# Linear attention in a fused graph layer: weights applied once to a running sum, biases folded into weights, normalising on ScalarE, the attention product in plain float32

## The chip, the core and the metric

The kernel runs on one core of a Trainium2 chip. Times are device microseconds (us) of one execution. All data are float32.

## The reference

A layer over 6250 nodes with 256 features and 106250 edges with 256 features, in three parts. Cut to what matters:

```python
xn = layernorm(x)                                   # no scale, no shift
# graph part: edges are sorted by dst
agg = segment_sum(edge_attr, dst, 6250)
gnn = xn + leaky_relu(agg @ W1.T + b1) @ W2.T + b2
# linear attention over all nodes, 8 heads of 32
q, k, v = xn @ wq + bq, xn @ wk + bk, xn @ wv + bv
q, k = elu(q) + 1, elu(k) + 1
kv    = einsum('lhd,lhe->hde', k, v)                # sum over all nodes
k_sum = k.sum(nodes)
mix   = (q @ kv) / (q @ k_sum + 1e-6) @ wo + bo
x = x + gnn + mix
x = x + moe(layernorm(x))                           # two experts of eight, gelu, final layernorm
```

## The kernel before

Nodes are worked on in 25 blocks of 250 (`BLK`), each two tiles of 125 (`TOK`); x stays in SBUF. Edges come as 104 loads of 1 MB (`load_pair`, L142) into `ring`, which has four places; a pair of loads is summed into 32-row windows by one-hot matmuls (`sum_groups`, L174), and the windows are added into `aggT` (`sum_windows`, `add_window`). Every place where float32 precision is wanted on the faster path of TensorE is a triple of matmuls (`three_products`, L72) over a high part (rounded copy, made by ScalarE) and a low part (the difference, made by VectorE or GpSimd). A plain float32 `pe.matmul` shows as two records in the trace.

There are four stages, each a block with one instruction stream for each engine. Within one, `run_steps` (L61) calls `step(k, k % 2)`: some steps written out, the others in a loop of two steps, and some written out at the end. The order in a step is written by hand, waits are on counters. What is made from block k is used one to three steps later.

**Stage A** (first block, L313 to L585), keys and values. SyncE's step issues the pair k+4 of edges, each behind `edges_used`, then x of block k+6. VectorE's step begins with the wait for x of block k+4, then `onehot2`, statistics (`bn_stats`), `normalize` of block k+2 (L431), low part of the transposed block, `bn_aggr` and the seed of the root, whose iterations GpSimd runs (`newton_root`), `kf` for block k-1 (L477), and the bias addition `kvt` for block k (L484). ScalarE makes the high part, and Exp and Relu for the key features (L361, L363). TensorE transposes block k+1, multiplies block k with key and value weights together (512 columns, L75 to L77 into `psKV`), and adds k-transposed times v of block k-1 to the running sum in `psA` (L585, 130 columns, two of which are ones for `k_sum`). 28 of the 52 pairs of edges are summed in this stage. Behind the last step VectorE masks the sum to the heads, and high and low parts of it (`kvm`) are made. The weights wq and wo are loaded during step 0 and split in steps 23 and 24.

**Stage B** (L676 on, `step`), queries and attention, with the other 24 pairs of edges. For block k: normalise again (VectorE, L806), transpose, three products with wq (`psQ`), Exp and Relu with bias bq (ScalarE, L706, L707), min and add to `qf` (VectorE, L841), high part (ScalarE, L718), low part (GpSimd, L778), three products with `kvm` (four groups of three, 132 columns, the last four for the normalizer), division, transpose, high and low, three products with wo, addition to x. GpSimd adds xn and the output biases to x (L772, L776).

**Stage C** (`step3`, L859 on), the two dense layers of the graph part, three products each. VectorE's step is: wait for `mv3_ready` and `z_ready`, `hf` = leaky relu (L867), `bn_stats` of block k-4 (L874), addition of the result to x for block k-3 (L880), copy of the statistics of block k-5 from `mvs` to `mv` (L884), `bn_aggr` (L888). ScalarE makes high parts and `z`; GpSimd the low part of the sums `ag` (L783) and of `hf` (L787).

**The last stage** is the mixture of experts; the diff doesn't touch it.

## Time and profile before

| | |
|---|---|
| median of 3 runs | 924.03 us |
| the runs | 919.32, 928.02, 924.03 us |
| span of the profiled execution | 926.7 us |
| TensorE busy | 805.6 us (87%) |
| VectorE busy | 676.0 us (73%) |
| ScalarE busy | 361.9 us (39%) |
| GpSimd busy | 442.2 us (48%) |
| read from and written to memory | 127.72 MB |

The span is from the first to the last instruction of one execution. It lies between the shortest and the longest of the three times, and the device time of that execution itself is not given apart from it. The busy shares are averages over stages that have different limits, so they are read stage by stage below.

### The profile page before, as it was taken

What the parts mean: (1) busy time and instruction counts of PE and PEld (TensorE: products, weight loads), DVE (VectorE), ACT (ScalarE), POOL (GpSimd) and SP (SyncE); (2) the same over time, 40 slices, a digit from 0 to 9 for tenths busy, and PEclk for the clock granted to TensorE, in tenths of its full rate; (3) what the DMA queues carried; (4) which work ended last, traced back from release to release, by engine and by line L of the source; (5) the groups of instructions that cost most, each with busy time, mean ns of one, the idle gap of its engine ahead of it and who ended that gap; (6) DMA issues with size and microseconds to landing.
All of it is one profiled execution on the core that took longest, in us unless ns stands there. A gap on an engine that the chain in (4) does not pass through costs nothing. (4 is left out here: it accounts for less than half of the span.)

```text
span 926.7 us, 21372 instructions
## 1 busy us (share of the span) xinstructions
PE 805.6 (87%) x6996; PEld 693.7 (75%) x6996; DVE 676.0 (73%) x1563; ACT 361.9 (39%) x795; POOL 442.2 (48%) x836
## 2 busy tenths in 40 slices
PE   1578888888989999999999877569999999999992
PEld 0345556565666888888889777369999999999992
DVE  4765767676756888888766999556777777778774
ACT  1122222212324444444445444154555555555540
POOL 4632333333105554455456666013666666666664
PEclk9999999999999999999999999869999999999997
DMA  6998999998779776667200000030000000000001
GB/s 195 295 268 249 251 253 254 254 256 254 282 276 350 294 270 240 238 248 272 92 24 1 0 0 0 12 102 1 15 21 21 22 21 22 22 22 22 22 24 44
DMA packets 73300, 127.72 MB, mean 138 GB/s; under 512 B 3188, under 2 KB 19376, under 8 KB 73264
## 3 DMA queue, kind: packets, MB, share of 16 engines
q1 hardware_dynamic: 70968, 125.18, 42.2%
q10 hardware_dynamic: 2296, 2.09, 0.7%
q8 instruction: 20, 0.33, 0.1%
q14 instruction: 16, 0.13, 0.0%
HBM read 120.85 MB, written 6.40 MB: 137 GB/s over the span
## 5 line engine op out<-in xcount | busy, mean ns | idle before, releaser
L183 PE MATMUL ps<-ring,oh 128*32 128x256 f32 x1664 | 114.9, 396 | 51.2 <-DMA ring<-in_edge 20.8
L243 POOL TENSOR_TENSOR nw<-ny 125x2 f32<-125x2 f32 x150 | 45.6, 304 | 202.1 <-DVE ny L233 194.3
L1152 ACT ACTIVATE g<-ps,eb 128x250 f32<-128x250 f32 x200 | 82.4, 464 | 131.9 <-PE ps L77 131.8
L75 PE MATMUL ps<-xs,e 128*128 128x250 f32 x400 | 116.2, 291 | 3.4 <-DVE e L1336 2.9
L183 PEld LDWEIGHTS ps<-ring,oh 128*32 128x32 f32 x1664 | 45.4, 111 | 93.7 <-issue 67.3
L77 PE MATMUL ps<-xs,e 128*128 128x250 f32 x400 | 113.9, 285 | 0.0
L75 PE MATMUL ps<-e,gs 128*125 128x256 f32 x400 | 112.6, 282 | 0.9 <-DVE z L1283 0.9
L76 PE MATMUL ps<-xs,e 128*128 128x250 f32 x400 | 113.3, 283 | 0.0
L77 PE MATMUL ps<-e,gs 128*125 128x256 f32 x400 | 112.3, 281 | 0.0
L76 PE MATMUL ps<-e,gs 128*125 128x256 f32 x400 | 112.2, 281 | 0.0
L1313 DVE TENSOR_TENSOR gs<-g,gs 128x500 fp32r<-128x500 f32 x100 | 69.4, 695 | 27.6 <-ACT gs L1158 26.1
L361 ACT ACTIVATE ek<-kvt 125x256 f32<-125x256 f32 x50 | 20.5, 410 | 168.3 <-DVE kvt L484 168.3
L1321 DVE TENSOR_SCALAR zn<-z,mvs,ny 125x256 f32<-125x256 f32 x50 | 64.5, 1330 | 24.1 <-POOL ny L249 24.1
L75 PEld LDWEIGHTS ps<-xs,e 128*128 128x128 f32 x400 | 77.6, 194 | 4.0 <-issue 3.2
L76 PEld LDWEIGHTS ps<-xs,e 128*128 128x128 f32 x400 | 78.3, 196 | 0.0
L77 PEld LDWEIGHTS ps<-xs,e 128*128 128x128 f32 x400 | 77.5, 194 | 0.0
L75 PEld LDWEIGHTS ps<-e,gs 128*125 128x125 f32 x400 | 74.1, 185 | 1.0 <-issue 1.0
L778 POOL TENSOR_TENSOR qs<-qf,qs 128x500 fp32r<-128x500 f32 x25 | 32.5, 1298 | 88.7 <-ACT qs L718 88.7
L76 PEld LDWEIGHTS ps<-e,gs 128*125 128x125 f32 x400 | 74.4, 186 | 0.0
L77 PEld LDWEIGHTS ps<-e,gs 128*125 128x125 f32 x400 | 74.3, 186 | 0.0
L169 DVE TENSOR_TENSOR oh<-rowrel,iota 128x320 f32<-128x320 f32 x52 | 28.3, 545 | 61.8 <-DMA x<-in_x 61.5
L205 PEld LDWEIGHTS ps<-oh,rows 128*128 128x128 f32 x416 | 60.4, 191 | 13.1 <-issue 10.8
(217 smaller groups left out, 2376.5 us busy)
## 6 DMA issues: line engine op xcount, KB each, us to landing
ring<-in_edge SPq DMA_DIRECT2D x104, 1024.0 KB, 8.4
x<-in_x SPq DMA_DIRECT2D x25, 250.0 KB
out_x<-o SPq DMA_DIRECT2D x25, 250.0 KB
raw<-in_w SPq DMA_DIRECT2D x4, 512.0 KB, 4.7
kf<-in_dst_t SPq DMA_DIRECT2D x1, 416.0 KB, 5.5
wraw<-in_wk ACTq DMA_DIRECT2D x1, 256.0 KB, 4.9
wraw<-in_wv ACTq DMA_DIRECT2D x1, 256.0 KB, 8.4
wraw<-in_wq ACTq DMA_DIRECT2D x1, 256.0 KB, 5.9
```

Source lines behind the costliest of these rows:

```text
L75: pe.matmul(out, ah, bh, start=first, stop=False)
L76: pe.matmul(out, ah, bl, start=False, stop=False)
L77: return pe.matmul(out, al, bh, start=False, stop=last)
L169: dve.tensor_tensor(oh2[:, par], rowrel[:, bass.ds(2 * u, 2)].unsqueeze(2).to_broadcast([128, 2, WIN]), iota[:, 0:WIN].unsqueeze(1).to_bro ...
L183: last = pe.matmul(psR[32 * g:32 * g + 32, h, :], oh1[:, par, 8 * h + 2 * g + j, :], ring[:, 2 * par + h, g, j * D:(j + 1) * D], start=(j ...
L205: last = pe.matmul(psW[:, f, SHIFT * h:SHIFT * h + WIN], rows[:, par, h, 128 * f:128 * f + 128], oh2[:, par, h, :], start=(h == 0 and f == ...
L243: pool.tensor_tensor(w, y, y, ALU.mult).then_inc(root_step, 1)
L361: act.activation(ek[:, t, :].rearrange("p (a n) -> p a n", a=2), kvt[:, kp, t, 0:2, 0:128], ACT.Exp)
L778: pool.tensor_tensor(qs[1][:, kp], qf[:], qs[0][:, kp].bitcast(F32), ALU.subtract)\
L1152: last = act.activation(g[:, j, i, :], psF[j][:, i, :], ACT.Gelu, bias=eb1[:, c // FC, c % FC:c % FC + 1])
L1313: dve.tensor_tensor(gs[1][:, par, 2 * j:2 * j + 2, :], g[:, j], gs[0][:, par, 2 * j:2 * j + 2, :].bitcast(F32), ALU.subtract).then_inc(gl_ ...
L1321: last = dve.tensor_scalar(zn[:, t, :], z5[:, par, t, :], mvs[:, par, t, 0:1], ny[:, par, t, :], ALU.subtract, ALU.mult)
```

## The change

1. **Stage A.** Instead of the sum of k times v over nodes, the sum of xn-transposed times k is kept (256 by 256), and the value weight is applied once behind the last step: a short product of `kx` with wv, and with ones for `k_sum`. So the value projection goes from each step; TensorE's products with weights have 256 columns and not 512, the plain float32 matmuls of the running sum 256 and not 130.
2. **Biases.** ScalarE's normalising adds 1 to each element (xn + 1). The bias and the correction for that 1 are folded into the weights once (`fold_row`), with column sums of the weights on TensorE. elu(u)+1 = max(min(exp(u), 1), u+1) is then one Exp with bias -1 and one operation min, max on VectorE that reads PSUM. Relu, the two bias additions, and their buffers go.
3. **Normalising** in stages A and B is on ScalarE (Identity with scale and bias), with `rstd` and 1 - mean x `rstd` made by GpSimd in three tiny operations a block in A and kept for B. xn has four buffers in A, and the loops of ScalarE and TensorE in A are unrolled by four.
4. **Attention product** in B: `qf` and `kvm` stay float32; four plain matmuls take the place of twelve, and ScalarE's high and GpSimd's low part of `qf` go. VectorE's `qf` now releases `psQ`.
5. **Loads.** The three bias rows are spread over 128 partitions (before: two over 125, and a small one); wq is loaded at the start instead of at step 0.
6. **Stage C.** VectorE's copy of `mv` and the wait for `mv3_ready` stand behind `hf`, and in front of `bn_stats`. Buffers are renamed: `hf` has two of its own, `z` has one in the ring's memory, `ag` its own.

```diff
-def run_steps(eng, step, first, low, doubles, end):
+def run_steps(eng, step, first, low, rounds, end, unroll=2):
...
+    def normalize(act, b, out, scalars):
+
+        for t in range(2):
+            n = 2 * b + t
+            last = act.activation(out[:, t, :], x[:, bass.ds(n, 1), :].rearrange("p o d -> p (o d)"), ACT.Identity,
+                                  bias=scalars(t)[1], scale=scalars(t)[0])
+        return last
...
+    def fold_row(dve, i, half, w, one, sums, done):
+
+        dve.tensor_scalar(fold[:, i, :], brow[:, i, :], one, 1.0 / D, ALU.add, ALU.mult).then_inc(folded, 1)
+        dve.wait_ge(colsum_ps, sums)
+        dve.wait_ge(folded, done + 1)
+        dve.scalar_tensor_tensor(fold[:, i, :], psC[:, half, :], -1.0 / D, fold[:, i, :], ALU.mult, ALU.add)\
+           .then_inc(folded, 1)
+        dve.wait_ge(folded, done + 2)
+        dve.tensor_tensor(w, w, fold[:, i, :].unsqueeze(1).to_broadcast([128, KC, D]), ALU.add).then_inc(folded, 1)
...
+            act.dma_start(wraw[:, :, 0, :], weight("wk")).then_inc(wk_in, 16)
+            for i, name in enumerate(("bk", "bv", "bq")):
+                act.dma_start(brow[:, i, :], bcast(a[name], 128)).then_inc(b_in, 16)
+            act.dma_start(wraw[:, :, 1, :], weight("wv")).then_inc(wv_in, 16)
+            act.dma_start(wqraw[:], weight("wq")).then_inc(wq_in, 16)
...
+                if live(k + 2):
+                    act.wait_ge(shift_ready, k + 3)
+                    if due(k - 1):
+                        act.wait_ge(kx_summed, k - 1)
+                    normalize(act, k + 2, xn[:, (kq + 2) % 4],
+                              lambda t: (ny[:, kp, t, :], ns[:, kp, t, :])).then_inc(xn_ready, 1)
                 if live(k):
-                    for t in range(2):
-                        act.wait_ge(kvt_ready, 2 * k + t + 1)
-                        if due(2 * k + t - 1):
-                            act.wait_ge(kf_ready, 2 * k + t - 1)
-                        act.activation(ek[:, t, :].rearrange("p (a n) -> p a n", a=2),
-                                       kvt[:, kp, t, 0:2, 0:128], ACT.Exp)
-                        act.activation(rk[:, t, :].rearrange("p (a n) -> p a n", a=2),
-                                       kvt[:, kp, t, 0:2, 0:128], ACT.Relu).then_inc(ek_ready, 1)
+                    act.wait_ge(k_ps, k + 1)
+                    if due(k - 1):
+                        act.wait_ge(kf_ready, k - 1)
+                    act.activation(ek[:, kp], psK[kp][0:TOK], ACT.Exp, bias=minus1[0:TOK]).then_inc(ek_ready, 1)
...
+            act.wait_ge(kx_summed, NB)
+            act.activation(kx[:], psA, ACT.Copy).then_inc(kx_out, 1)
...
+                pool.tensor_tensor(mr[:], ny[:, kp], mvs[:, kp, :, 0:1], ALU.mult).then_inc(mr_ready, 1)
+                pool.wait_ge(mr_ready, b + 1)
+                pool.tensor_tensor(ns[:, kp], ones[0:TOK, 0:2].unsqueeze(2), mr[:], ALU.subtract).then_inc(shift_ready, 1)
+                pool.wait_ge(shift_ready, b + 1)
+                pool.tensor_copy(affine[:, bass.ds(2 * b, 2), :], rs[:, kp]).then_inc(affine_kept, 1)
...
+                    dve.scalar_tensor_tensor(kf[:, 1 - kp], ek[:, 1 - kp], 1.0, psK[1 - kp][0:TOK], ALU.min, ALU.max)\
+                       .then_inc(kf_ready, 1)
...
+                            last = pe.matmul(psA[:, c, :], xn[:, (kq + 3) % 4, t, 128 * c:128 * c + 128],
+                                             kf[:, 1 - kp, t, :], start=first, stop=end, skip_group_check=True)
+                    last.then_inc(kx_summed, 1)
+            run_steps(pe, step, -4, 3 + 1, 4, 26, unroll=4)
+            pe.wait_ge(kx_out, 1)
+            pe.wait_ge(folded, 6)
+            for c in range(KC):
+                for dc in range(KC):
+                    pe.matmul(psKV[:, c, 0:128], kx[:, dc, 128 * c:128 * c + 128], wraw[:, dc, 1, 128 * c:128 * c + 128],
+                              start=(dc == 0 and c == 0), stop=(dc == KC - 1), skip_group_check=True)
+                    last = pe.matmul(psKV[:, c, 128:129], kx[:, dc, 128 * c:128 * c + 128], ones[:, 0:1], start=False,
+                                     stop=(dc == KC - 1), skip_group_check=True)
...
-                    dve.scalar_tensor_tensor(qf[:], eq[:], 1.0, rq[:], ALU.min, ALU.add).then_inc(q_ready, 1)
+                    if due(k - 1):
+                        dve.wait_ge(att_ps, k - 1)
+                    dve.scalar_tensor_tensor(qf[:, kp], eq[:], 1.0, psQ, ALU.min, ALU.max).then_inc(q_ready, 1)
...
-                            last = three_products(pe, psN[:, t, c, :],
-                                                  [w[:, 1 - kp, c, TOK * t:TOK * t + TOK] for w in qs],
-                                                  [w[:, c, :] for w in kvm], True, True)
+                            last = pe.matmul(psN[:, t, c, :], qf[:, 1 - kp, c, TOK * t:TOK * t + TOK], kvm[:, c, :],
+                                             start=True, stop=True)
```

In stage C, VectorE's `step3`:

```diff
                 if live(k - 1):
-
-                    if due(k - 4):
-                        dve.wait_ge(mv3_ready, k - 4)
                     dve.wait_ge(z_ready, k)
...
                 if live(k - 4):
-                    if not live(k - 1) or isinstance(k, int) and k == 4:
-                        dve.wait_ge(x1_ready, k - 3)
-                    if not live(k - 1):
-                        dve.wait_ge(mv3_ready, k - 4)
+                    dve.wait_ge(x1_ready, k - 3)
+                if due(k - 4) and live(k - 5):
+                    dve.wait_ge(mv3_ready, k - 4)
+                    dve.tensor_scalar(mv[:, bass.ds(2 * (k - 5), 2), :], mvs[:, 1 - kp], 1.0, None, ALU.mult)\
+                       .then_inc(kept3, 1)
+                if live(k - 4):
                     for t in range(2):
...
-                if live(k - 5):
-                    if not live(k - 4):
-                        dve.wait_ge(mv3_ready, k - 4)
-                    dve.tensor_scalar(mv[:, bass.ds(2 * (k - 5), 2), :], mvs[:, 1 - kp], 1.0, None, ALU.mult)\
-                       .then_inc(kept3, 1)
```

## Rows read from the trace of the kernel before

**Rows 1.** Stretches: length, busy time (instructions) by engine, granted clock, DMA share, GB/s

```profile
46.00:278.00 232.00, 195.01 (x1608) 136.20 (x1607) 154.14 (x466) 59.23 (x152) 63.72 (x257) 1.00 0.88 260
...
463.50:479.40 15.90, 15.90 (x138) 15.58 (x137) 11.18 (x26) 8.97 (x20) 9.19 (x8) 1.00 0.11 35
...
507.19:567.95 60.76, 49.29 (x387) 46.17 (x385) 55.11 (x112) 29.55 (x64) 38.60 (x33) 1.00 0.00 0
```

**Rows 2.** Timeline of VectorE, heads of steps 4 and 20: start, length, idle before

```profile
81.08 0.49 DVE L169 TENSOR_TENSOR oh<-rowrel,iota 128x320 f32<-128x320 f32 x1 [2.07 <-DMA x<-in_x]
...
231.07 0.49 DVE L169 TENSOR_TENSOR oh<-rowrel,iota 128x320 f32<-128x320 f32 x1 [2.28 <-DMA x<-in_x]
```

**Rows 3.** DMA from 140 to 160, slices of 0.5: share in tenths, rate, landing

```profile
DMA  5899999999999983778999999999999983333899
GB/s 143 274 371 285 299 246 283 262 266 274 319 272 303 315 283 139 158 141 195 305 365 264 283 281 256 287 264 260 295 307 276 297 252 123 123 135 123 203 350 367
...
ring<-in_edge SPq DMA_DIRECT2D x5, 1024.0 KB, 13.5
```

**Rows 4.** Timeline of TensorE in step 21 of stage A

```profile
244.99 0.59 PE L552 MATMUL ps<-ident,xn 125*128 125x125 f32 x4
...
246.85 0.39 PE L76 MATMUL ps<-wkv,xt 128*125 128x512 f32 x1
...
247.08 0.39 PE L77 MATMUL ps<-wkv,xt 128*125 128x512 f32 x1
...
250.60 1.25 PE L205 MATMUL ps<-oh,rows 128*128 128x160 f32 x8
...
251.69 1.06 PE L585 MATMUL ps<-kvt,kf 125*128 125x130 f32 x8
...
252.59 0.59 PE L552 MATMUL ps<-ident,xn 125*128 125x125 f32 x4
```

**Rows 5.** Timeline of TensorE in stage B (PEld: weight load)

```profile
303.43 0.61 PE L947 MATMUL ps<-ident,xn 125*128 125x125 f32 x4
...
342.78 0.18 PEld L75 LDWEIGHTS ps<-wo,ats 128*125 128x125 f32 x1 [0.41 <-issue]
...
344.19 0.18 PEld L75 LDWEIGHTS ps<-kvm,qs 128*125 128x125 f32 x1
...
345.53 0.41 PEld L947 LDWEIGHTS ps<-ident,xn 125*128 125x128 f32 x4
...
463.50 0.61 PE L947 MATMUL ps<-ident,xn 125*128 125x125 f32 x4
```

**Rows 6.** Timelines of GpSimd and VectorE in stage C

```profile
537.31 1.16 POOL L783 TENSOR_TENSOR qs<-aggT,qs 128x500 fp32r<-128x500 f32 x1
539.74 1.27 POOL L787 TENSOR_TENSOR ats<-ring,ats 128x500 fp32r<-128x500 f32 x1 [1.27 <-ACT ats L744]
...
537.61 1.40 DVE L867 SCALAR_TENSOR_TENSOR ring<-rq 128x500 f32<-128x500 f32 x1 [0.21 <-DVE mvs L888]
538.93 0.74 DVE L874 BATCH_NORM_STATS2 bn<-x 125x6 f32 x2
539.82 0.69 DVE L880 TENSOR_TENSOR x<-x,ps 125x512 f32 x1 [0.15 <-DVE bn L874]
540.43 0.61 DVE L884 TENSOR_SCALAR mv<-mvs 125x4 f32 x1
...
572.70 0.67 DVE L867 SCALAR_TENSOR_TENSOR qf<-eq 128x500 f32<-128x500 f32 x1
...
577.73 0.16 DVE L884 TENSOR_SCALAR mv<-mvs 125x4 f32<-125x4 f32 x1
```

**Rows 7.** Timeline at the end of stage A, ScalarE and TensorE

```profile
274.18 0.42 ACT L377 ACTIVATE kvm<-kf 128x264 fp32r<-128x264 f32 x1 [2.29 <-DVE kf L536]
...
275.55 1.07 PE L183 MATMUL ps<-ring,oh 128*32 128x256 f32 x16 [2.14 <-PEq L313]
```

**Rows 8.** DMA issues of the whole execution: a bias load, KB

```profile
bkv<-in_bk ACTq DMA_DIRECT2D x1, 125.0 KB
```

## What I predicted before the run

> **What bounds the kernel now.** I read the stretches by engine first, then the DMA slices inside one step, then the order of instructions around each wait. The span is 926.7 us. It falls into four parts, of which the change touches three: A, the key/value stage with its edge sums (0 to about 275 us); B, the query and attention stage with the remaining edge sums (275 to about 488); C, the two dense layers of the graph part (to about 588). What comes after 588 is computed as before, and I take it as unmoved.
>
> A is paced by the loads of x, not by an engine. TensorE is busy 195.0 of 232 us [rows 1]. VectorE begins each step by waiting for its block of x, 2.07 us at step 4 and 2.28 us at step 20; from 81.08 to 231.07 lie 16 steps, so 9.37 us a step [rows 2]. The DMA slices show why this is bandwidth and not latency [rows 3]: each slice is 0.5 us. The share never falls to zero, but in every step it lies for some 2 us at 0.3 with 123 GB/s. 0.3 is 5 engines of 16, and 125 partitions divide by 5. These five carry all of x on top of their part of the edges and never rest. A step gives each 64 packets of edges (1024 of 2 KB over 16) and 50 of x (250 of 1 KB over 5), and 9.37/114 is 82 ns a packet.
>
> When x has all been loaded, from step 20 on, TensorE paces: a step takes 252.59-244.99 = 7.60 us with hardly a gap [rows 4]. B is paced by TensorE as well: 19 steps between 303.43 and 463.50, 8.42 us each [rows 5], and in the order of instructions the groups follow one another without a pause. C is not: TensorE works 49.3 of 60.8 us, and VectorE 55.1 [rows 1]; part of VectorE's time is standing still behind GpSimd [rows 6].
>
> **Part A.** The projection goes from 512 to 256 columns: 12 products a block. At 512 columns they start 247.08-246.85 = 0.23 us apart [rows 4]; at 256 columns (the output projection) 12 take 344.19-342.78 = 1.41 us, 0.118 each [rows 5]. Saved: 12 x 0.115 = 1.38 us. The running sum goes from 4 plain matmuls of 130 columns (8 records, 252.59-251.69 = 0.90 us) to 4 of 256 columns, which no row shows as a whole. The 160-column plain matmuls take 251.69-250.60 = 1.09 us for 8 records, 0.136 each, so 0.85 ns a column [rows 4]; 8 records at 256 columns are 1.74 us. Lower bound: the 1.09 us of 160 columns; upper: twice the 130-column group, 1.80. I take 1.74, so +0.84. TensorE saves 0.54 us a block.
>
> That counts only where TensorE paces: the five steps 20 to 24, 5 x 0.54 = **-2.7 us**. In the 20 steps before, the saving turns into more waiting, because the loads of edges and x are the same. VectorE loses the bias addition and the normalising, ScalarE gains two normalising operations of 256 columns (about 0.4 us each, by the 0.42 for 264 columns [rows 7]) and loses the two for Relu; GpSimd gets three tiny operations a block. All of it lies inside the 9.37 us. The moved consumers still have room: statistics are made two steps before ScalarE needs them, and xn has four buffers. The fold of the bias rows (twice three operations at step 21, some 3 us of VectorE, an estimate by the 0.6 us of its 512-column operations [rows 6]) fits into the room left by the two additions and the normalising, and has three steps until it is needed.
>
> The early bias loads were two of 125 KB on 125 partitions [rows 8], so 50 packets on each of the five engines, 4.1 us at 82 ns. Now there are three of 128, over all sixteen (the edges, 128 partitions too, run at up to 371 GB/s at a full share [rows 3]), 24 packets each, 2.0 us. The query weight is only loaded earlier. So the five engines end **-2.1 us** earlier (bounds 0 and -4.1). The Trainium skill, page "DMA: Bandwidth & Descriptors", section "Why a DMA increments its semaphore by 16 and not by 1", says that a DMA uses the largest number up to 16 that divides the partition count; the 123 GB/s at a share of 0.3 agree.
>
> At the end of A, ScalarE waited 2.29 us for the masked sum and TensorE stood 2.14 us until the next stage [rows 7]. Added: a copy of 128x512 (between the 0.42 for 264 columns and twice that; I take 0.6), 16 short matmul records (8 at the 0.11 of rows 4 and 8 shorter, 1.5 us), two hand-overs of about 0.1. Taken away: the high copy of 0.42, the low part of about the same, and the waits around them, some 1.2. Net **+1.5 us** (0 to +3).
>
> **Part B.** The attention product was 12 products with 132 columns; the group takes 345.53-344.19 = 1.34 us [rows 5]. It becomes 4 plain matmuls, for which the 130-column group of A stands: 0.90 us plus 2 columns, 0.92. Saved 0.42 us (bounds: 0.25, if each record costs the 0.136 of 160 columns; 0.45). TensorE is busy without a gap up to 479.4 [rows 1], which holds 23 of 25 blocks: **-9.7 us**. The rest is hidden below TensorE: the query features lose four ScalarE operations for one, GpSimd loses a subtraction of the size of those in rows 6 (1.27 us), VectorE its normalising. The new wait is on q_ready: the bank of q is now released by VectorE's qf, not by ScalarE. Queued behind it on TensorE are the products of the next block; q is read at the start of a step of 8.42 us and its bank is wanted again a step later, and VectorE's part between is one operation of 0.67 (as hf alone in rows 6), so the wait should be open when TensorE comes to it.
>
> By the Trainium skill, page "FP8 and Floating Point Precision", section "TensorE Precision Notes", a true FP32 product takes four passes, against the three of the split form. Counted by columns alone the change would then lose on this product; counted by the 0.90 us in rows 4 it gains. The short products are spaced 1.34/12 = 0.112 us at 132 columns and 0.118 at 256, so columns are not what sets them.
>
> **Part C.** VectorE does the same five things a step in another order [rows 6]. In the order before, hf starts at 537.61 but lasts 1.40 us against 0.67 alone (at 572.70): it stands until GpSimd's subtraction of 537.31 to 538.47 is over. The small copy of mv lasts 0.61 against 0.16 (577.73): it stands until GpSimd's 539.74 to 541.01 is over. And 0.21 us go to a wait on its own bn_aggr. The step is 60.76/16 = 3.80 us [rows 1]. It is really a ring: from the end of hf 0.73 until GpSimd begins (ScalarE's copy lies between), GpSimd 1.27 and 1.16, then hf 0.6. With the copy straight behind hf it is free, the 0.21 is hidden, and VectorE comes to the next hf about 1.8 us after the last (bn_stats 0.89, addition 0.61, bn_aggr some 0.3, about what is left of the step) instead of 2.6. There it meets GpSimd's first subtraction and gets in between the two: 0.73+1.27+0.63 = 2.63 us. Then the second subtraction runs when the copy comes and holds it for 1.16 us; GpSimd's next two, 1.27 and 1.16, follow, and hf comes after them: 1.16+1.27+1.16+0.63 and the gaps, about 4.36. I expect the two to alternate, (2.63+4.36)/2 = 3.5 us. **-4.8 us** over 16 steps. Bounds: 3.0 (24 products at 0.118 and hand-overs) gives -12.8; 4.35 each time gives +8.8.
>
> **Sum.** -2.7 -2.1 +1.5 -9.7 -4.8 = -17.8 us. Against the profiled span of 926.7 that is 908.9. The median of the three runs is 2.7 us lower than this span, so I predict **906 us**.
>
> **The rivals.**
> - A gets shorter everywhere, since the loop through VectorE, TensorE and the next issue is what paces, and not the five DMA engines. For it: an edge load takes 13.5 us to land [rows 3], so latency is in the loop. Against: the flat 123 GB/s with no slice at zero. It gives 0.54 us for each of 21 more steps, -11.3, so 895. Chance 0.13.
> - C does not gain. GpSimd takes its second subtraction first each time (3.8 us a step, 911), or holds copy and hf each time (4.35, 920). For it: nothing in the rows shows an order between the two. Chance 0.20.
> - The plain product costs four thirds of the three. Then B's group takes 1.79 us instead of 1.34, +10.3 where I have -9.7: 926. Against it stand the 0.90 us of rows 4. Chance 0.06. (The four passes of the page named above would be a reason for this case.)
> - Slower than before: TensorE has more idle time in A, and its granted clock falls from 2.4 to 1.2 GHz. A step of 7.06 us of work would take 14.1, 4.7 more than the 9.37 of the loads; from four such steps on the change is no gain, ten give 953. Against: the clock stood at 1.00 at a busy share of 0.81 in C [rows 1]; A would have (195.0-25 x 0.54)/232 = 0.78. Chance 0.08, other stalls of that size included.
> - The forecast, 0.53, with its own range 897 to 915.
>
> **How the numbers follow.** The measurement can tell about 1% from no change: 914.8 and 933.3 are the limits. Faster by over 1%: 0.48 of the forecast's 0.53, 0.13, and 0.11 of the second rival, 0.72. Within: 0.05+0.09+0.06 = 0.20. Slower: 0.08. The range 891 to 919 leaves out the last two rivals and the worst end of the second.
>
> **What would show it.** Right: x waits in VectorE at the head of A's steps that are longer than 2.3 us at an unchanged 9.3 to 9.4 us; 7.0 us a step from 20 on; 8.0 us in B, the att group at 0.92 us; C's steps between 3.0 and 3.8, with hf at 0.67 in some. Wrong: shorter steps in A before x is through (first rival); 3.8 or more in C; a PEclk below 9 in A; TensorE idle in B before the products of a block, with q_ready as releaser.

## The result, and the profile after

| | before | after |
|---|---|---|
| median of 4 runs | 925.86 us | 897.71 us |
| lowest to highest | 919.32 to 928.02 | 895.94 to 901.75 |
| span of the profiled execution | 926.7 us | 894.6 us |
| TensorE, VectorE, ScalarE, GpSimd busy | 805.6, 676.0, 361.9, 442.2 us | 790.2, 592.7, 363.2, 415.0 us |

The ratio is 0.9723 with a 95% interval of 0.9693 to 0.9753: that is 25.6 us less (28.4 to 22.9). The medians differ by 28.2 us, the two profiled spans by 32.1. I had predicted 906 us, range 891 to 919. The ratios here and below leave out three executions at a lower granted clock, one of a_att3 (1143.9 us at 0.66) and two of a_only (1145.8 us at 0.66, 1020.8 us at 0.74). Stages by the two traces, cut at the first instruction of B, at the third `hf` (497.81 and 478.33; the first two run beside the end of B) and at the first `vroot` of the last stage:

| stage | before | after | difference | predicted |
|---|---|---|---|---|
| A | 275.40 | 265.54 | -9.9 | -3.3 |
| B | 222.41 | 212.79 | -9.6 | -9.7 |
| C | 90.40 | 79.83 | -10.6 | -4.8 |
| last | 338.5 | 336.4 | -2.1 | 0 |

First the busy time by stretch, in the columns of [rows 1].

```profile
46.00:225.00 179.00, 150.66 (x1268) 109.43 (x1267) 81.71 (x251) 53.73 (x99) 68.80 (x300) 0.96 0.90 264
225.00:265.50 40.50, 37.58 (x332) 28.31 (x330) 21.73 (x47) 11.76 (x21) 5.16 (x20) 1.00 0.90 311
293.40:446.60 153.20, 153.20 (x1522) 125.55 (x1521) 105.17 (x210) 65.21 (x114) 46.03 (x37) 1.00 0.71 246
446.60:478.30 31.70, 27.77 (x231) 26.82 (x230) 20.09 (x43) 13.54 (x27) 12.63 (x11) 1.00 0.06 19
478.30:558.00 79.70, 73.83 (x621) 68.31 (x619) 74.89 (x179) 40.82 (x88) 58.52 (x55) 1.00 0.00 0
```

The limits have stayed where they were: loads of x in A, TensorE without a gap in B, and in C a ring in which TensorE now works 93% of the stage. Next, VectorE at the heads of steps 4 and 20 of A (start, length, idle before), which answer to [rows 2]:

```profile
81.47 0.49 DVE L174 TENSOR_TENSOR oh<-rowrel,iota 128x320 f32<-128x320 f32 x1 [4.83 <-DMA x<-in_x]
...
225.39 0.49 DVE L174 TENSOR_TENSOR oh<-rowrel,iota 128x320 f32<-128x320 f32 x1 [4.16 <-DMA x<-in_x]
```

VectorE waits 4 to 5 us a step for x instead of 2 to 3: its work went, its wait grew. But the 16 steps take 143.92 us, 9.00 each, not 9.37. The DMA slices from 140 to 160, as in [rows 3], still show the share of 0.3 at some 120 to 150 GB/s, the five engines alone, in every step:

```profile
DMA  9999999999833369999999999999533395899999
GB/s 276 270 279 291 377 291 297 307 324 324 266 119 123 143 184 174 358 324 289 289 285 283 361 319 313 324 326 348 148 131 143 135 164 121 233 328 391 305 295 358
```

TensorE where x is through, which answers to [rows 4] (L594 is a step's first operation, L627 the running sum):

```profile
236.06 0.59 PE L594 MATMUL ps<-ident,xn 125*128 125x125 f32 x4
...
237.92 0.28 PE L77 MATMUL ps<-wk,xt 128*125 128x256 f32 x1
238.04 0.28 PE L75 MATMUL ps<-wk,xt 128*125 128x256 f32 x1
...
241.40 1.89 PE L627 MATMUL ps<-kf,xn 125*128 125x256 f32 x8
243.13 0.59 PE L594 MATMUL ps<-ident,xn 125*128 125x125 f32 x4
```

A step is 243.13-236.06 = 7.07 us (predicted 7.06) and the running sum 243.13-241.40 = 1.73 (predicted 1.74). The end of A, against [rows 7]:

```profile
259.95 1.89 PE L627 MATMUL ps<-kf,xn 125*128 125x256 f32 x8
...
261.88 0.60 ACT L422 ACTIVATE kx<-ps 128x512 f32<-128x512 f32 x1 [2.39 <-PE ps L627]
262.53 0.49 PE L635 MATMUL ps<-wraw,kx 128*128 128x128 f32 x2 [0.69 <-ACT kx L422]
...
264.51 0.42 DVE L566 TENSOR_TENSOR kvm<-ps,mask 128x256 f32<-128x256 f32 x1 [3.75 <-PE ps L637]
...
265.54 0.49 DVE L174 TENSOR_TENSOR oh<-rowrel,iota 128x320 f32<-128x320 f32 x1 [0.33 <-PEq L354]
```

From the last sum to B are 5.59 us, where the kernel before took 3.05 (its last sum began at 272.35, B at 275.40). B, weight loads and matmuls of TensorE, against [rows 5]:

```profile
332.71 0.98 PEld L1018 LDWEIGHTS ps<-kvm,qf 128*125 128x125 f32 x8
333.62 0.47 PEld L976 LDWEIGHTS ps<-ident,xn 125*128 125x128 f32 x4
...
293.40 0.59 PE L976 MATMUL ps<-ident,xn 125*128 125x125 f32 x4
...
446.62 0.59 PE L976 MATMUL ps<-ident,xn 125*128 125x125 f32 x4
```

The attention product takes 0.91 us instead of 1.34. 19 steps take 153.22 us, 8.06 each instead of 8.42. C, VectorE and GpSimd, against [rows 6]:

```profile
507.06 1.30 DVE L899 SCALAR_TENSOR_TENSOR qf<-ring 128x500 f32<-128x500 f32 x1
508.29 0.16 DVE L904 TENSOR_SCALAR mv<-mvs 125x4 f32 x1
...
510.01 0.88 DVE L899 SCALAR_TENSOR_TENSOR qf<-eq 128x500 f32<-128x500 f32 x1
510.81 1.14 DVE L904 TENSOR_SCALAR mv<-mvs 125x4 f32 x1
...
506.66 1.17 POOL L829 TENSOR_TENSOR ag<-aggT,ag 128x500 fp32r<-128x500 f32 x1
509.10 1.26 POOL L833 TENSOR_TENSOR ats<-qf,ats 128x500 fp32r<-128x500 f32 x1 [1.27 <-ACT ats L789]
510.46 1.47 POOL L829 TENSOR_TENSOR ag<-aggT,ag 128x500 fp32r<-128x500 f32 x1
511.89 1.25 POOL L833 TENSOR_TENSOR ats<-qf,ats 128x500 fp32r<-128x500 f32 x1
513.11 1.16 POOL L829 TENSOR_TENSOR ag<-aggT,ag 128x500 fp32r<-128x500 f32 x1
```

Steps alternate, as predicted: one `mv` copy costs nothing (0.16), the next stands 1.14 us behind GpSimd. `hf` ends at 508.36, 510.89 and, in the next step, 514.80: 2.53 and 3.91 us apart. The mean is 3.23 us instead of 3.80.

### The profile page after: what moved, and what is told of

Its sections match the earlier page's. It is cut to its first block and busy times, and to the rows that moved or that the text cites. A ratio compares the mean times of both kernels' runs of the same rounds, so it can differ in the third digit from the quotient of the medians.

```text
span 894.6 us, 20816 instructions
## 1 busy us (share of the span) xinstructions
PE 790.2 (88%) x6924; PEld 686.1 (77%) x6924; DVE 592.7 (66%) x1346; ACT 363.2 (41%) x720; POOL 415.0 (46%) x887
## 5 line engine op out<-in xcount | busy, mean ns | idle before, releaser
L248 POOL TENSOR_TENSOR nw<-rs 125x2 f32<-125x2 f32 x150 | 52.3, 349 | 177.1 <-DVE rs L238 169.2
L75 PE MATMUL ps<-xs,e 128*128 128x250 f32 x400 | 114.9, 287 | 4.3 <-DVE e L1362 2.9
L77 PE MATMUL ps<-xs,e 128*128 128x250 f32 x400 | 112.7, 282 | 0.0
L76 PE MATMUL ps<-xs,e 128*128 128x250 f32 x400 | 112.1, 280 | 0.0
L174 DVE TENSOR_TENSOR oh<-rowrel,iota 128x320 f32<-128x320 f32 x52 | 26.4, 508 | 100.3 <-DMA x<-in_x 90.2
L1347 DVE TENSOR_SCALAR zn<-z,mvs,rs 125x256 f32<-125x256 f32 x50 | 64.4, 1328 | 26.4 <-POOL rs L254 26.4
L75 PEld LDWEIGHTS ps<-xs,e 128*128 128x128 f32 x400 | 76.4, 191 | 4.8 <-issue 3.2
L627 PE MATMUL ps<-kf,xn 125*128 125x256 f32 x200 | 54.5, 420 | 28.0 <-DVE kf L491 28.0
L76 PEld LDWEIGHTS ps<-xs,e 128*128 128x128 f32 x400 | 77.0, 192 | 0.0
L77 PEld LDWEIGHTS ps<-xs,e 128*128 128x128 f32 x400 | 76.3, 191 | 0.0
L821 POOL TENSOR_TENSOR xnb<-xn,b_out 125x512 f32<-125x512 f32 x25 | 32.5, 1302 | 92.4 <-ACT xn L277 91.8
L627 PEld LDWEIGHTS ps<-kf,xn 125*128 125x128 f32 x200 | 38.9, 204 | 37.6 <-DVE kf L491 32.5
```

Of the source, the lines that this page charges most:

```text
L75: pe.matmul(out, ah, bh, start=first, stop=False)
L76: pe.matmul(out, ah, bl, start=False, stop=False)
L77: return pe.matmul(out, al, bh, start=False, stop=last)
L174: dve.tensor_tensor(oh2[:, par], rowrel[:, bass.ds(2 * u, 2)].unsqueeze(2).to_broadcast([128, 2, WIN]), iota[:, 0:WIN].unsqueeze(1).to_bro ...
L248: pool.tensor_tensor(w, y, y, ALU.mult).then_inc(root_step, 1)
L627: last = pe.matmul(psA[:, c, :], xn[:, (kq + 3) % 4, t, 128 * c:128 * c + 128], kf[:, 1 - kp, t, :], start=first, stop=end, skip_group_che ...
```

## The experiments

Twelve kernels were run. Three quantities are read from each trace. The step under x is the distance of VectorE's heads of steps 4 and 20, by 16. The tail of A runs from the head of step 20 to the first instruction of B. B+C runs from there to `vroot`, where the last stage begins. Ratios are against the kernel before on the same chip.

| kernel | median us | ratio, 95% | step under x | tail of A | B+C |
|---|---|---|---|---|---|
| before | 923.5 to 926.0 | | 9.37 | 44.33 | 312.8 |
| after | 897.71 | 0.9723 (0.9693 to 0.9753) | 9.00 | 40.15 | 292.6 |
| a_x16 | 858.55 | 0.9274 (0.9231 to 0.9317) | 7.51 | 40.14 | 293.3 |
| a_pad | 901.24 | 0.9748 (0.9705 to 0.9791) | 9.02 | 43.03 | 294.1 |
| a_sum_late | 900.62 | 0.9745 (0.9700 to 0.9790) | 9.14 | 40.17 | 292.0 |
| a_sum_front | 897.12 | 0.9706 (0.9662 to 0.9750) | 9.16 | 38.94 | 292.1 |
| a_dve_pad | 896.69 | 0.9706 (0.9684 to 0.9728) | 8.86 | 41.86 | 292.3 |
| b_corder | 912.36 | 0.9894 (0.9853 to 0.9934) | 9.02 | 44.33 | 301.3 |
| a_cundo | 910.64 | 0.9856 (0.9822 to 0.9891) | 9.10 | 40.16 | 303.1 |
| a_att3 | 909.89 | 0.9851 (0.9822 to 0.9879) | 9.17 | 40.16 | 301.0 |
| a_only | 922.35 | 0.9972 (0.9947 to 0.9997) | 9.26 | 41.82 | 313.4 |
| b_x16 | 889.35 | 0.9622 (0.9587 to 0.9658) | 7.57 | 45.61 | 311.3 |
| a_copyact | 892.31 | 0.9642 (0.9602 to 0.9682) | 9.14 | 40.16 | 285.0 |
| a_x16_copyact | 851.70 | 0.9204 (0.9186 to 0.9222) | 7.58 | 40.19 | 286.2 |

**Do five DMA engines pace A?** a_x16, on the kernel after:

```diff
-                sp.dma_start(x[:, bass.ds(2 * b, 2), :], xv[:, bass.ds(2 * b, 2), :]).then_inc(
-                    first_x[b] if isinstance(b, int) and b < 4 else x_in[par], 16)
+                for lo, hi in ((0, 112), (112, TOK)):
+                    sp.dma_start(x[lo:hi, bass.ds(2 * b, 2), :], xv[lo:hi, bass.ds(2 * b, 2), :]).then_inc(
+                        first_x[b] if isinstance(b, int) and b < 4 else x_in[par], 16)
...
-                        dve.wait_ge(x_in[kp], 8 * k + (16 - 8 * kp))
+                        dve.wait_ge(x_in[kp], 16 * k + (32 - 16 * kp))
```

> After, with each load of x cut in two: partitions 0 to 111, and 112 to 124. Theory (the five DMA engines that carry x pace the key/value stage): 112 partitions spread over sixteen engines, so a step's 64+250/16 = 80 packets an engine at 82 ns are 6.6 us, and TensorE paces with its 7.06; some 18 steps of 9.0 go to 7.1, about -35 us: 860. Rival (the latency loop from landing through VectorE, TensorE and the next issue paces): the step stays at 8.9 to 9.0 and the time at 895 to 900.

858.55 us, 39 us under the kernel after. The slices from 140 to 160 of this kernel, then its stretch from 81 to 189 (columns of [rows 1]):

```profile
DMA  9999999999999999999999999999999999999999
GB/s 295 225 291 213 317 307 389 389 393 381 332 328 352 246 240 283 227 307 227 301 319 369 389 381 389 328 338 356 238 236 285 250 293 254 305 326 344 389 383 375
...
81.00:189.00 108.00, 105.31 (x935) 76.50 (x934) 59.49 (x183) 39.95 (x73) 52.25 (x221) 1.00 1.06 316
```

The stretches at 0.3 are gone, all engines are busy all the time, and the step is 7.51 us. The theory stands: same bytes, same waits, only the spread over the engines differs. That 112 partitions spread over all sixteen is what the Trainium skill, page "DMA: Bandwidth & Descriptors", section "Why a DMA increments its semaphore by 16 and not by 1", leads one to expect; the full share agrees. The step is 0.4 us over the forecast 7.1: TensorE works 105.3 of 108 us here and the DMA engines are full at 316 GB/s, so both are near their limit.

b_x16 is the same edit on the kernel before:

> Before, with each load of x cut in two: partitions 0 to 111, and 112 to 124. Theory (five DMA engines pace the stage): steps of 9.0 to 9.4 go to TensorE's 7.6 and some DMA on top, about 8.0, -22 to -30 us: 898; the gain is smaller than the 39 us on after, since TensorE has 0.54 us more to do a step. Rival (the split helps only with the change in place): under -5 us.

889.35 us, -34.6, more than expected. TensorE works all of the stretch from 81 to 189; below it the slices from 140 to 160 and the landing of the edges in them:

```profile
81.00:189.00 108.00, 108.00 (x917) 76.94 (x916) 91.42 (x290) 35.27 (x84) 42.51 (x171) 1.00 0.88 312
...
DMA  9403399999999999603199999999999703969999
GB/s 373 133 0 119 111 377 414 397 418 397 377 410 414 381 371 365 154 4 111 74 381 414 393 422 402 340 406 406 381 401 367 207 4 45 82 242 410 401 401 414
...
ring<-in_edge SPq DMA_DIRECT2D x6, 1024.0 KB, 5.3
```

The step of 7.57 is TensorE's own 7.60 of [rows 4], with no DMA on top, and in each step there is a slice in which next to nothing is loaded (0, 4 and 4 GB/s). So the loads do not need the change, and with the edit in place the change's saving on TensorE is worth next to nothing under x (7.51 for 7.57), since the loads then take about as long as TensorE.

**Why did the step under x fall from 9.37 to 9.00?** Three edits on the kernel after, each against one possible cause. a_pad adds TensorE time:

```diff
...
+                        for _ in range(3):
+                            pe.matmul(bank(6)[0:TOK, 0:D], xt[0][:, kp, 0, TOK * t:TOK * t + TOK], wk[0][:, 0, :],
+                                      start=True, stop=True)
```

> After, with six more products of 256 columns behind the key projection of each block from block 4 on, into a bank that nothing reads: 6 x 0.118 = 0.7 us of TensorE a step. Theory (five DMA engines pace, TensorE's time does not count while x is loading): steps up to 20 stay at 8.9 to 9.0, only the five after 20 grow, +3.5 us. Rival (TensorE's time is part of the loop, and its saving is why the step fell from 9.3 to 8.9): each of 21 steps grows by 0.4 to 0.7, +8 to +14 us.

The step under x is 9.02, unchanged. Only the tail grew, 43.03-40.15 = 2.9 us. TensorE's saving is not what shortened the step. (From 46 to 225 TensorE is busy for 156.80 us here and for 150.66 in the kernel after; the granted clock was 1.00 here and 0.96 there, so the added work shows only in part in the busy time.) a_sum_late and a_sum_front move the second half of the edge sums, and with it the issue of the second edge load and of x:

```diff
                     for t in range(2):
-                        if t == 1:
-                            sum_groups(pe, k + 2, kp, 1)
                         for c in range(KC):
...
                     last.then_inc(k_ps, 1)
+                    if live(k + 2, FIRST_PAIRS):
+                        sum_groups(pe, k + 2, kp, 1)
```

> After, with the second half of the edge sums of a step moved behind both halves of the key projection (it stands between them), so it comes some 0.7 to 0.9 us later, and with it the issue of the second edge load and of x. Theory (the distance of the two edge sums, 2.6 us before and 1.9 after, is why the step fell): the step goes back to 9.2 to 9.3, +5 to +6 us. Rival (the distance is of no account): no change, within 1 us.

> After, with the second half of the edge sums moved ahead of the key projection, straight behind the first. Theory (distance of the two sums): the second load and x are issued 0.8 us earlier, and the step falls below 8.8 us, -3 to -6 us. Rival (distance of no account, or the second edge load then waits for its landing and holds TensorE): no gain, 0 to +3 us.

9.14 and 9.16 us: later and earlier issue give the same, so my theory of the distance fell. a_dve_pad gives VectorE its traffic back (`junk` is a tile of its own):

```diff
...
+                if not isinstance(k, int):
+                    for i in range(3):
+                        dve.wait_ge(junked, 3 * k + (i - 8))
+                        dve.tensor_tensor(junk[:], w, w, ALU.add).then_inc(junked, 1)
```

> After, with three more float32 additions of 128x512 in VectorE in each of 18 steps of the key/value stage, 2 us a step, about the traffic that the change took from it; VectorE waits 4.2 to 5.2 us a step for x there, so nothing is late. Theory (the loads themselves run faster where VectorE moves less data): the step goes from 9.0 to 9.3 us or more, +4 to +6 us. Rival (VectorE's traffic is of no account for the loads): steps of 9.0 to 9.2, within 2 us.

The heads of steps 4 and 20 of VectorE in this kernel, then in b_corder (below), whose stage A is the code of the kernel before:

```profile
81.14 0.49 DVE L174 TENSOR_TENSOR oh<-rowrel,iota 128x320 f32<-128x320 f32 x1 [2.70 <-DMA x<-in_x]
...
222.89 0.49 DVE L174 TENSOR_TENSOR oh<-rowrel,iota 128x320 f32<-128x320 f32 x1 [2.14 <-DMA x<-in_x]
```

```profile
81.86 0.49 DVE L169 TENSOR_TENSOR oh<-rowrel,iota 128x320 f32<-128x320 f32 x1 [2.06 <-DMA x<-in_x]
...
226.13 0.49 DVE L169 TENSOR_TENSOR oh<-rowrel,iota 128x320 f32<-128x320 f32 x1 [1.68 <-DMA x<-in_x]
```

With the padding the waits are as short as before the change, yet the step is 8.86, the shortest of all with x in one load, so that theory fell too. And b_corder runs the old stage A at 9.02. The same code gives 9.37 and 9.02 (before, b_corder), and 9.00, 9.10, 9.17, 9.26 and 9.14 (after, a_cundo, a_att3, a_only, a_copyact; two of them have one tile more in memory), means of 9.2 and 9.1. So scatter between executions, up to 0.35 us a step or 5.6 us over the 16, covers the whole difference that I had been looking for, and no effect of the change is left to see. What makes the loads of one execution faster than those of another was not tried.

**What is A worth, then?** a_only is the kernel after with the edits of a_cundo and a_att3 (below) together.

> After, with both the three-part attention product and VectorE's old order in the dense layers: of the change, the key/value stage and ScalarE's normalising are left. Theory (the key/value stage gains only behind its loads of x; that the profiled execution of after went faster through the loads is scatter between executions, as the dense-layer run on the kernel before also had steps of 9.02 us there instead of 9.37): -2 to -4 us against before, 921 to 923. Rival (the change makes the loads themselves faster, as the two first traces show it, -9.9 us): 915 to 917.

Ratio 0.9972, interval 0.9947 to 0.9997: -2.6 us, between -4.9 and -0.3. The forecast of -3.3 for A lies in it, the -9.9 of the two first traces doesn't. B+C has its length of before again (313.4 against 312.8), so nothing else of the change shows there. In the profiled execution of this kernel the granted clock fell behind the last x, after TensorE had waited 1.84 us for `kf`; the stretch from 231 to 237, in the columns of [rows 1]:

```profile
231.00:237.00 6.00, 5.97 (x38) 4.23 (x42) 4.62 (x14) 1.57 (x3) 3.40 (x15) 0.72 0.61 226
```

The running sum in it took 3.25 us, and 1.99 at the same place in the kernel after, and the tail is 41.82 instead of 40.15 us.

**C.** b_corder changes only VectorE's order, on the kernel before; a_cundo undoes it on the kernel after.

```diff
-                    if due(k - 4):
-                        dve.wait_ge(mv3_ready, k - 4)
                     dve.wait_ge(z_ready, k)
...
                 if live(k - 4):
...
+                    dve.wait_ge(x1_ready, k - 3)
+                if due(k - 4) and live(k - 5):
+                    dve.wait_ge(mv3_ready, k - 4)
+                    dve.tensor_scalar(mv[:, bass.ds(2 * (k - 5), 2), :], mvs[:, 1 - kp], 1.0, None, ALU.mult)\
+                       .then_inc(kept3, 1)
+                if live(k - 4):
                     for t in range(2):
...
```

> Before, with only the order of VectorE in the dense layers changed as in the change. Theory (the new order alone gives what that stage gained): steps of 2.5 and 3.9 us in turn instead of 3.80, -9 to -10.6 us: 916. Rival (the second buffer of hf and the freed tile for z share in it): less than half of it, -4 us, and steps near 3.5.

> After, with VectorE's order in the dense layers as it was before. Theory: steps of 3.8 us again, hf at 1.40 us in each, +9 to +10.6 us: 907. Rival (the order matters little once the buffers differ): under +4 us.

B+C falls by 11.6 us in b_corder and grows by 10.4 in a_cundo. Cut at the third `hf`, C alone is 90.40 us before and 79.95 in b_corder, 79.83 after and 90.44 in a_cundo. VectorE in b_corder shows the same alternation as the kernel after:

```profile
520.52 1.30 DVE L864 SCALAR_TENSOR_TENSOR ring<-rq 128x500 f32<-128x500 f32 x1
521.75 0.16 DVE L869 TENSOR_SCALAR mv<-mvs 125x4 f32 x1
...
523.48 0.90 DVE L864 SCALAR_TENSOR_TENSOR qf<-eq 128x500 f32<-128x500 f32 x1
524.30 1.13 DVE L869 TENSOR_SCALAR mv<-mvs 125x4 f32 x1
```

In a_cundo `hf` lasts 1.39 to 1.42 us again in each of the steady steps, one of them:

```profile
534.84 1.40 DVE L901 SCALAR_TENSOR_TENSOR qf<-ring 128x500 f32<-128x500 f32 x1 [0.21 <-DVE mvs L922]
```

The order alone makes the gain of C; the moved tile and the second buffer add nothing.

**B.** a_att3 puts the three-part product back into the kernel after, with ScalarE's copy and GpSimd's subtraction (`kvs` are the two parts of `kvm`; to make room for them `xnb` takes the place of a buffer of `xn` that B doesn't use). TensorE's part of the edit:

```diff
-                            last = pe.matmul(psN[:, t, c, :], qf[:, 1 - kp, c, TOK * t:TOK * t + TOK], kvm[:, c, :],
-                                             start=True, stop=True)
+                            last = three_products(pe, psN[:, t, c, :],
+                                                  [w[:, 1 - kp, c, TOK * t:TOK * t + TOK] for w in ag],
+                                                  [w[:, c, :] for w in kvs], True, True)
```

> After, with the attention product in three parts again: ScalarE's copy and GpSimd's subtraction of the query features are back, the group is 12 products of 132 columns. Theory (TensorE's time is all that counts in the attention stage): the group takes 1.34 us instead of 0.91, the step 8.42 instead of 8.06, and 23 to 25 blocks give +9 to +11 us: 908. Rival (part of the 9.6 us came from the work that ScalarE and GpSimd lost): more than +13 us, with TensorE waiting for the low part. Other rival (the time of the group is hidden): under +3 us.

The median grows by 12 us, B by 8.4 (221.23 against 212.79) and C not at all (79.80). The first weight load of the product and of what follows it:

```profile
346.27 0.19 PEld L75 LDWEIGHTS ps<-kvs,ag 128*125 128x125 f32 x1
...
347.61 0.41 PEld L994 LDWEIGHTS ps<-ident,xn 125*128 125x128 f32 x4
```

1.34 us, and the step is 8.44 (19 steps from 296.98 to 457.40). So 8.4 of the 9.6 us of B are the product. The other 1.2 are no sign of what ScalarE, VectorE and GpSimd no longer do: B of b_corder, which is the code of the kernel before, takes 221.30 us, as long as B of a_att3, while the profiled execution of before took 222.41.

**A version that beats both.** The copy that stands behind GpSimd can go to ScalarE. In a_copyact VectorE no longer has it and waits for `mv3_ready` and `kept3` in front of `hf`; ScalarE gets:

```diff
+                if due(k - 4) and live(k - 5):
+                    act.wait_ge(mv3_ready, k - 4)
+                    act.activation(mv[:, bass.ds(2 * (k - 5), 2), :], mvs[:, 1 - kp], ACT.Copy).then_inc(kept3, 1)
```

> After, with the small copy of the statistics in the dense layers moved from VectorE to ScalarE. Theory (the copy that stands 1.13 us behind GpSimd makes every other step 3.93 us instead of 2.53): with it gone, steps near TensorE's 2.95 us in place of 3.22, -4 to -6 us. Rival (VectorE then stalls at another operation, as hf behind both subtractions): no gain or a loss, steps of 3.2 to 3.9, 0 to +15 us.

892.31 us, and B+C is 7.6 us shorter, more than expected. VectorE and GpSimd in C, then the stretch from 500 to 528 (columns of [rows 1]):

```profile
508.39 0.92 DVE L908 SCALAR_TENSOR_TENSOR qf<-eq 128x500 f32<-128x500 f32 x1 [0.21 <-DVE mvs L920]
...
511.26 0.84 DVE L908 SCALAR_TENSOR_TENSOR qf<-ring 128x500 f32<-128x500 f32 x1 [0.30 <-DVE mvs L920]
...
508.72 1.61 POOL L832 TENSOR_TENSOR ag<-aggT,ag 128x500 fp32r<-128x500 f32 x1
510.30 1.27 POOL L836 TENSOR_TENSOR ats<-qf,ats 128x500 fp32r<-128x500 f32 x1
511.53 1.61 POOL L832 TENSOR_TENSOR ag<-aggT,ag 128x500 fp32r<-128x500 f32 x1
...
514.33 1.61 POOL L832 TENSOR_TENSOR ag<-aggT,ag 128x500 fp32r<-128x500 f32 x1
...
500.00:528.00 28.00, 28.00 (x241) 28.00 (x240) 23.90 (x60) 19.58 (x52) 28.00 (x21) 1.00 0.00 0
```

The step is (514.33-508.72)/2 = 2.80 us. Neither TensorE nor GpSimd has a gap: both are busy for 28.00 of 28.00 us. TensorE's 24 products at the 0.118 us of [rows 5] are 2.83 us, so C has come to TensorE's own length. GpSimd's first subtraction takes 1.61 us where it took 1.16 in the kernel before [rows 6], so GpSimd's lack of gaps does not show that it holds the stage; whether it does as well was not tried. Together with the split loads:

> After, with both the x loads cut in two (partitions 0 to 111, 112 to 124) and the small copy of the dense layers on ScalarE. Theory (the two limits lie in different stages and add): -39 and -5 us against after, 854, better than both kernels. Rival (what the loads give is partly taken back in the later stages): over 860.

851.70 us, ratio 0.9204 (0.9186 to 0.9222), 2.3 us better than expected. The two gains add.

## Why the prediction was right or wrong

**Right: what paces A.** That five engines carry x and set the step was shown by a_x16 and b_x16 (-39 and -35 us). The first rival, a loop of latencies in which TensorE's saving counts in every step, is refuted by a_pad (six more products a step changed nothing under x) and by a_x16. TensorE's step of 7.07 and the sum of 1.73 came as worked out.

**Near in total by luck, with two misses inside that cancel: the rest of A.** From the head of step 20 on I expected -2.7 for five shorter steps and +1.5 for the end, -1.2 together. The column "tail of A" shows -4.2: 44.33 in both executions with the old stage A, 40.15 or 40.16 in four of the five with the new one as it is (41.82 in a_only). The end cost 5.59-3.05 = +2.54, of which 0.84 is the longer last sum, counted in the steps: +1.7 for the predicted +1.5. The steps themselves gave more. From the transposes behind the last x to the last sum, the kernel before took 272.35-236.36 = 35.99 us, after 259.95-229.02 = 30.93: -5.06 instead of some -2.7. From the head of step 20 to these transposes it is 3.63 us instead of 5.29, another -1.66. The missed part of the -5.06 is idle time of TensorE in the kernel before that is gone after: 1.0 us behind VectorE's one-hots in the first of these steps, 0.6 behind them in the last, and 1.1 between them for which the records name no releaser. The first of them in the kernel before, then what a_dve_pad, with its additions still in step 20, makes of the kernel after:

```profile
237.94 1.07 PE L183 MATMUL ps<-ring,oh 128*32 128x256 f32 x16 [0.99 <-DVE oh L160]
```

```profile
228.73 1.07 PE L188 MATMUL ps<-ring,oh 128*32 128x256 f32 x16 [1.30 <-DVE oh L165]
```

The term that failed is the -2.7: it counts TensorE's shorter work alone and takes VectorE's lighter load as hidden everywhere, and behind the last x it wasn't. With some 2 us of additions back in that one step TensorE waits 1.30 us for the one-hots again, and the tail is 41.86 instead of 40.15 us. That a lighter VectorE is the cause of all of the missed part, and of the -1.66, is not shown. The five engines' earlier start (-2.1, bounds 0 to -4.1) can't be told from the scatter of the loads: step 4 begins at 81.08 and 81.86 in the two traces with the old stage A, and at 81.47, 81.34, 81.82, 81.13 and 81.61 in those with the new one. It is nearer to the lower bound, 0. Net, A is worth -2.6 (a_only, -4.9 to -0.3) for the predicted -3.3.

**Right: B, if a little less than the first two traces say.** The group came at 0.91 for 0.92, B at -9.6 for -9.7. But the step gained 0.36 to 0.38 us rather than 0.42, and 23 blocks of 0.36 to 0.38 are 8.3 to 8.7 us. That is what a_att3 gives back (8.4) and what b_corder's B is longer than that of the kernel after (8.5); the last 1.1 us are the scatter of B in the kernel before, so -9.7 was met that closely by luck. The wait on `q_ready` never held TensorE: it is busy for 153.20 of 153.20 us. The rival that a plain product costs four thirds of three parts would have made the group 1.79 us. The prediction's reading that columns are not what sets these products holds for one side only. The plain product does go with its columns: 0.90/4, 1.09/4, 0.91/4 and 1.73/4 us at 130, 160, 132 and 256 columns are all 1.69 to 1.73 ns a column. A single product of the three-part form takes 0.23 us at 512 columns and 0.118 at 256, so 0.45 and 0.46 ns a column, but still 0.112 at 132. So the plain product costs 3.8 times a single one where columns count. By the Trainium skill, page "FP8 and Floating Point Precision", section "TensorE Precision Notes", a true FP32 product takes four passes; the 3.8 agrees. The change gains because the three-part form is hardly cheaper at 132 columns than at 256: 3 x 0.112 = 0.34 us against 0.23. What holds a single product at 0.112 us there was not tried.

**Mis-sized: C.** The mechanism held in both its halves: `hf` gets in between GpSimd's two subtractions, and in the next step the copy stands behind the second. The step that failed is "-4.8 us over 16 steps", from 2.63 and 4.36. They measured 2.53 and 3.91. For the longer one I had 1.16+1.27+1.16+0.63 and 0.14 of gaps; in the trace the three subtractions behind the `hf` of 510.89 end at 511.93, 513.14 and 514.27, and the next `hf` at 514.80, so it is 1.04+1.21+1.13+0.53 without a gap. And I multiplied by the 16 steps of my row, where the stage has 25 blocks: 10.6 us at 3.80-3.23 = 0.57 are some 18 steps. b_corder and a_cundo put C at -10.5 and -10.6. The second rival, no gain in C, is refuted.

**The last stage** was taken as unmoved. Its length is 338.5 before and 336.4 after, and 334.9 to 340.5 over the other twelve kernels, which all leave it alone; in one of these two traces its weight load took 8.15 us and in the other 7.16. So the -2.1 lies within the scatter.

**The clock.** The rival of a lower clock came only in small. The granted clock was 0.96 on average from 46 to 225 where it had been 1.00, so still at 2.4 GHz but for short stretches, and VectorE waited 4 to 5 us for x there, so it cost nothing: a_pad and a_sum_front, at 1.00 from 46 to 225, have steps of 9.02 and 9.16. Behind the last x it does cost: the stretch at 0.72 in a_only made its tail 1.7 us longer. So part of what that kernel is short of in A can be the clock, which was below 1.00 from 46 to 225 in the five traces with the new stage A as it is and in neither of the two with the old one; how much over its ten executions is not known.

Adding up: -2.6 (A), -9.6 (B) and -10.6 (C) are -22.8, where I had -17.8. Of the 5.0 us between, C is 5.8 and A takes 0.7 back. The ratio says -25.6 with an interval of -28.4 to -22.9, so the sum lies 0.1 us outside its near end, and with 8.4 for B it is 1.3 outside: some of the gain isn't placed. The 32.1 of the two traces is more than either, as the profiled execution of before had slow loads of x (9.37, where the same code also took 9.02) and that of after fast ones (9.00 of 9.00 to 9.26), and as the last stage differed by 2.1.

## What to carry to other kernels

Count the partitions of a load before anything is done to engines: here the whole change gave some 26 us, and cutting loads of 125 partitions into 112 and 13 gave 35 on the kernel before. A stage that waits for loads can scatter between executions by more than a small edit is worth (here up to 5.6 us), so a difference between two traces there wants a second execution of the same code, or a kernel in which the rest is undone, before a cause is looked for. And an instruction of 0.16 us that stands behind another engine can hold a ring of steps, each waiting for the last, for 1.1: order the engine so that it isn't the next thing in front of what the ring waits for, or give it to an engine that doesn't stand. A form that is cheaper by its columns need not be cheaper for narrow products: measure both at the width that is used.

## What was unexpected of the hardware

- Loads at a full share don't always move the same: b_x16 and a_x16 have the same loads, about the same step and from 81 to 189 the same mean (312 and 316 GB/s), but from 140 to 160 an edge load lands in 5.3 us in the one and in 13.3 in the other, and the slices of b_x16, with pauses between, reach 422 GB/s while those of a_x16, without any, stay at or below 393. What holds them was not tried.
- A plain float32 product of 256 columns costs 1.73/4 = 0.43 us against 3 x 0.118 = 0.35 for the three-part one; at 132 columns it is 0.91/4 = 0.23 against 0.34. The plain one goes with the columns at both widths, the three-part one hardly changes between them.
- GpSimd's subtraction of `ag` takes 1.17 or 1.47 us in the kernel after and 1.61 in each step of a_copyact, where VectorE was busy for 23.90 of 28.00 us. The 1.47 are those of a subtraction that begins while `hf` runs (510.46, `hf` from 510.01 to 510.89). So VectorE standing behind GpSimd isn't the only way in which the two slow each other; why was not tried.
